# First layer's attention: scores of four heads into four banks, products of two heads in turn, the next sample's projections behind them

## The diff under test

TensorE's order in a step becomes: scores of all four heads (first keys of the four, then second keys of the four), each head in a bank of its own (1, 2, 4, 5); the variance products of the sample ahead; v and gate projections; q and k projections, which now wait for the decay products of heads 0 and 1, as they fill banks 1 and 2; outputs of heads 0 and 1 in turn, part by part, then of heads 2 and 3. On VectorE the four decay products come first in the step and the rotary products after the gate; the statistics of the newest sample come before the gated product og. The instructions are the same in number and size.

```diff
@@ -361,22 +361,50 @@
         rv = w_b[:, 0:16].rearrange("p (a n) -> p a n", a=2)
         rr = w_b[:, 16:32].rearrange("p (a n) -> p a n", a=2)
         rrw = w_b[:, 512:1024]
+        score_banks = [banks[k] for k in (1, 2, 4, 5)]
         LAG_A = 6
 
         def pe_a(pe):
+            def scores(b, p):
+                pe.wait_ge(SA["rotk"], SA.n("rotk", b + 1))
+                pe.wait_ge(SA["m"], SA.n("m", b * H0))
+                for key in range(NT):
+                    q = slice(key * 128, T)
+                    to = slice(0, T) if key == 0 else slice(T, S_LEN)
+                    for h in range(H0):
+                        r = slice(h * DK0, (h + 1) * DK0)
+                        ins = nc.tensor.matmul(score_banks[h][:, to], qk[r, p, 1, key * 128:(key + 1) * 128],
+                                               qk[r, p, 0, q], start=True, stop=True, tile_position=(h * DK0, 0))
+                        if key == NT - 1:
+                            ins.then_inc(SA["s"], 1)
+
+            def outputs(b, p, pair):
+                pe.wait_ge(SA["m"], SA.n("m", b * H0 + 2 * pair + 2))
+                if pair == 0:
+                    pe.wait_ge(SA["v"], SA.n("v", b + 1))
+                    pe.wait_ge(SA["os"], SA.n("os", b))
+                for part in range(3):
+                    for c in range(2):
+                        h = 2 * pair + c
+                        o = banks[6][c * 64:(c + 1) * 64, pair * T:(pair + 1) * T]
+                        v = vt[:, p, :, h * DV0:(h + 1) * DV0]
+                        where = (0, c * 64)
+                        if part == 0:
+                            ins = nc.tensor.matmul(o[:, 0:128], v[:, 0, :], AT[:, h, 0:128], start=True, stop=True,
+                                                   tile_position=where)
+                        elif part == 1:
+                            ins = nc.tensor.matmul(o[:, 128:256], v[:, 0, :], AT[:, h, 128:256], start=True,
+                                                   stop=False, tile_position=where)
+                        else:
+                            ins = nc.tensor.matmul(o[:, 128:256], v[:, 1, :], AT[:, h, T:S_LEN], start=False,
+                                                   stop=True, tile_position=where)
+                            ins.then_inc(SA["av"], 1)
+
             def step(s):
                 if s.i == 2:
                     pe.wait_ge(prep, 1)
-                if s.live(2):
-                    b, p = s.b(2), s.p(2)
-                    pe.wait_ge(LA["h"], LA.n("h", b + 1))
-                    pe.wait_ge(SA["rot"], SA.n("rot", b * 2))
-                    for k, (w, ws) in enumerate((("wq", "wqs"), ("wk", "wks"))):
-                        nc.tensor.matmul(banks[1][:, k * T:(k + 1) * T], col(PACK_A, pa, w), hT[:, p, :],
-                                         start=True, stop=True)
-                        ins = nc.tensor.matmul(banks[2][:, k * T:(k + 1) * T], col(PACK_A, pa, ws), hT[:, p, :],
-                                               start=True, stop=True)
-                    ins.then_inc(SA["qk"], 1)
+                if s.live(3):
+                    scores(s.b(3), s.p(3))
                 if s.live(4):
                     b = s.b(4)
                     pe.wait_ge(SA["sq"], SA.n("sq", b + 1))
@@ -389,6 +417,7 @@
                     ins.then_inc(SA["vr"], 1)
                 if s.live(2):
                     b, p = s.b(2), s.p(2)
+                    pe.wait_ge(LA["h"], LA.n("h", b + 1))
                     pe.wait_ge(SA["y"], SA.n("y", b - 3))
                     for t in range(NT):
                         ins = nc.tensor.matmul(banks[3][:, t * 256:(t + 1) * 256], hT[:, p, t * 128:(t + 1) * 128],
@@ -399,42 +428,17 @@
                         ins = nc.tensor.matmul(banks[0][:, c * T:(c + 1) * T], wg, hT[:, p, :],
                                                start=True, stop=True)
                     ins.then_inc(SA["gt_mm"], 1)
+                    pe.wait_ge(SA["m"], SA.n("m", (b - 1) * H0 + 2))
+                    pe.wait_ge(SA["rot"], SA.n("rot", b * 2))
+                    for k, (w, ws) in enumerate((("wq", "wqs"), ("wk", "wks"))):
+                        nc.tensor.matmul(banks[1][:, k * T:(k + 1) * T], col(PACK_A, pa, w), hT[:, p, :],
+                                         start=True, stop=True)
+                        ins = nc.tensor.matmul(banks[2][:, k * T:(k + 1) * T], col(PACK_A, pa, ws), hT[:, p, :],
+                                               start=True, stop=True)
+                    ins.then_inc(SA["qk"], 1)
                 if s.live(3):
-                    b, p = s.b(3), s.p(3)
-                    pe.wait_ge(SA["rotk"], SA.n("rotk", b + 1))
-                    pe.wait_ge(SA["v"], SA.n("v", b + 1))
-
-                    def scores(h):
-                        pe.wait_ge(SA["m"], SA.n("m", b * H0 + h - 1))
-                        r = slice(h * DK0, (h + 1) * DK0)
-                        bank = banks[4 + h % 2]
-                        nc.tensor.matmul(bank[:, 0:T], qk[r, p, 1, 0:128], qk[r, p, 0, :],
-                                         start=True, stop=True, tile_position=(h * DK0, 0))
-                        nc.tensor.matmul(bank[:, T:S_LEN], qk[r, p, 1, 128:256], qk[r, p, 0, 128:256],
-                                         start=True, stop=True, tile_position=(h * DK0, 0)).then_inc(SA["s"], 1)
-
-                    def outputs(h):
-                        pe.wait_ge(SA["m"], SA.n("m", b * H0 + h + 1))
-                        if h == 0:
-                            pe.wait_ge(SA["os"], SA.n("os", b))
-                        o = banks[6][(h % 2) * 64:(h % 2) * 64 + 64, (h // 2) * T:(h // 2) * T + T]
-                        v = vt[:, p, :, h * DV0:(h + 1) * DV0]
-                        where = (0, (h % 2) * 64)
-                        nc.tensor.matmul(o[:, 0:128], v[:, 0, :], AT[:, h, 0:128], start=True, stop=True,
-                                         tile_position=where)
-                        nc.tensor.matmul(o[:, 128:256], v[:, 0, :], AT[:, h, 128:256], start=True, stop=False,
-                                         tile_position=where)
-                        nc.tensor.matmul(o[:, 128:256], v[:, 1, :], AT[:, h, T:S_LEN], start=False, stop=True,
-                                         tile_position=where).then_inc(SA["av"], 1)
-
-                    scores(0)
-                    scores(1)
-                    outputs(0)
-                    scores(2)
-                    outputs(1)
-                    scores(3)
-                    outputs(2)
-                    outputs(3)
+                    outputs(s.b(3), s.p(3), 0)
+                    outputs(s.b(3), s.p(3), 1)
                 if s.live(1):
                     pe.wait_ge(SA["sg"], SA.n("sg", s.b(1)))
                     norm_transpose(pe, LA, 0, s.b(1), s.p(1), banks[0])
@@ -533,8 +537,11 @@
                     b = s.b(3)
                     dve.wait_ge(SA["s"], SA.n("s", b * H0 + h + 1))
                     dve.wait_ge(SA["av"], SA.n("av", (b - 1) * H0 + h + 1))
-                    nc.vector.tensor_tensor(out=AT[:, h, :], in0=banks[4 + h % 2][:, 0:S_LEN], in1=decA[:, h, :],
+                    nc.vector.tensor_tensor(out=AT[:, h, :], in0=score_banks[h][:, 0:S_LEN], in1=decA[:, h, :],
                                             op=ALU.mult).then_inc(SA["m"], 1)
+                if s.live(3):
+                    for h in range(H0):
+                        decayed(h)
                 if s.live(4):
                     b, p = s.b(4), s.p(4)
                     dve.wait_ge(SA["os"], SA.n("os", b + 1))
@@ -548,25 +555,23 @@
                     norm_apply(dve, LA, 0, s.b(1), s.p(1), X)
                 if s.live(2):
                     b, p = s.b(2), s.p(2)
+                    dve.wait_ge(SA["th"], SA.n("th", b + 1))
+                    dve.wait_ge(SA["u"], SA.n("u", b - 1))
+                    nc.vector.scalar_tensor_tensor(out=sg_a[:, p, :], in0=th_a[:, p, :], scalar=1.0,
+                                                   in1=banks[0][:, :], op0=ALU.add, op1=ALU.mult)\
+                        .then_inc(SA["sg"], 1)
+                if s.live(2):
+                    b, p = s.b(2), s.p(2)
                     dve.wait_ge(SA["qk"], SA.n("qk", b + 1))
                     dve.wait_ge(SA["rotk"], SA.n("rotk", b - 1))
                     nc.vector.tensor_tensor(out=t12[:, p, 0, :], in0=banks[1][:, :], in1=cosA,
                                             op=ALU.mult).then_inc(SA["rot"], 1)
                     nc.vector.tensor_tensor(out=t12[:, p, 1, :], in0=banks[2][:, :], in1=sinA,
                                             op=ALU.mult).then_inc(SA["rot"], 1)
-                if s.live(3):
-                    decayed(0)
-                    decayed(1)
-                if s.live(2):
-                    b, p = s.b(2), s.p(2)
-                    dve.wait_ge(SA["th"], SA.n("th", b + 1))
```

(15 more changed lines are left out.)

## The program it belongs to

```python
def _L0_attn_ref(x, Wq, Wk, Wv, Wg, Wo, gnorm_w):
    q = (x @ Wq.T).reshape(B, T, H, HEAD_K)
    k = (x @ Wk.T).reshape(B, T, H, HEAD_K)
    v = (x @ Wv.T).reshape(B, T, H, HEAD_V)
    g = (x @ Wg.T).reshape(B, T, H, HEAD_V)
    q, k = _apply_rotary(q, k)
    q = q * HEAD_K ** (-0.5)
    gamma = 1.0 - jnp.exp2(-5.0 - jnp.arange(H, dtype=jnp.float32))
    o = _chunk_retention(q, k, v, gamma)   # per head: (q k^T * gamma^(i-j), i >= j) @ v
    var = jnp.mean(o * o, axis=-1, keepdims=True)
    o = o * jax.lax.rsqrt(var + EPS) * gnorm_w
    o = o * (g * jax.nn.sigmoid(g))
    return o.reshape(B, T, H * HEAD_V) @ Wo.T
```

## Where the time went without the edit

| whole span | PE | PEld | DVE | ACT | POOL |
|---|---|---|---|---|---|
| busy us | 1284.8 | 1121.4 | 1040.2 | 998.6 | 517.0 |
| share | 90% | 78% | 72% | 70% | 36% |

### Its profile

One profiled execution on the slowest core, in us unless ns is written; L12 is line 12 of the kernel. 1 busy time (PEld: TensorE's weight loads), 2 busy tenths in 40 slices (PEclk: granted clock), 3 DMA queues, 4 the chain that ended last, 5 costly groups with the idle time before them and its releaser, 6 DMA issues.

```text
span 1435.1 us, 31473 instructions
## 1 busy us (share of the span) xinstructions
PE 1284.8 (90%) x9376; PEld 1121.4 (78%) x9376; DVE 1040.2 (72%) x3073; ACT 998.6 (70%) x2787; POOL 517.0 (36%) x741
## 2 busy tenths in 40 slices
PE   5999996799999999999976889999985899899997
PEld 3777775699999999999974677887774666678886
DVE  4555554577777777777868889998886788676775
ACT  1222222699999999999964777888873888666665
POOL 1333332153233233332345433222225564144555
PEclk8999996799999999999997999999997999999999
DMA  7000000200000000000000000000000000000001
GB/s 269 2 6 5 5 6 4 114 3 3 4 3 2 4 2 2 2 2 5 3 9 23 14 13 8 2 3 7 6 9 27 19 17 9 2 12 12 23 12 30
DMA packets 23643, 25.21 MB, mean 18 GB/s; under 512 B 2016, under 2 KB 22496, under 8 KB 23152
## 3 DMA queue, kind: packets, MB, share of 16 engines
q1 hardware_dynamic: 23536, 23.91, 5.3%
HBM read 21.70 MB, written 2.20 MB: 17 GB/s over the span
## 4 chain that ended last, share of the span: by engine, by line
PE 28%; DVE 12%; issue 6%; ACT 5%; POOL 1%; DVEq 0%; DMA 0%; POOLq 0%; ACTq 0%
PE bank L263 4%; PE bank L1070 4%; PE bank L264 3%; PE bank L1439 3%; PE bank L265 3%; DVE w_d L1566 2%; PE bank L1003 2%; PE bank L1015 1%; DVE st L290 1%; PE bank L1026 1%; ACT w_a L1457 1%; DVE xn L327 1%; PE bank L335 1%; PE bank L1080 1%; DVE w_d L1170 1%
## 5 line engine op out<-in xcount | busy, mean ns | idle before, releaser
L817 ACT ACTIVATE w_ab<-bank,pb 128x256 f32<-128x256 f32 x512 | 259.4, 507 | 17.2 <-PE bank L265 15.4
L908 DVE TENSOR_TENSOR lo_b<-w_ab,hi_b 128x512 fp32r<-128x512 f32 x256 | 185.5, 725 | 111.0 <-ACT hi_b L818 107.8
L818 ACT ACTIVATE hi_b<-bank,pb 128x256 fp32r<-128x256 f32 x512 | 261.8, 511 | 0.0
L925 POOL TENSOR_TENSOR sT<-sT,w_b 128x256 f32<-128x256 f32 x112 | 103.4, 923 | 259.3 <-DVE w_b L843 259.1
L263 PE MATMUL bank<-xp_hi,w_hi 128*128 128x256 f32 x512 | 167.4, 327 | 6.7 <-ACT hi_b L818 6.0
L311 POOL TENSOR_TENSOR ve<-mv,epsilons 128x2 f32<-128x2 f32 x128 | 34.2, 267 | 325.5 <-DVE mv L294 325.3
L263 PE MATMUL bank<-hi_b,w_hi 128*128 128x256 f32 x512 | 143.3, 280 | 0.3 <-DVE lo_b L908 0.3
L265 PE MATMUL bank<-xp_hi,w_lo 128*128 128x256 f32 x512 | 143.3, 280 | 0.0
L264 PE MATMUL bank<-xp_lo,w_hi 128*128 128x256 f32 x512 | 143.2, 280 | 0.0
L265 PE MATMUL bank<-hi_b,w_lo 128*128 128x256 f32 x512 | 142.9, 279 | 0.0
L264 PE MATMUL bank<-lo_b,w_hi 128*128 128x256 f32 x512 | 142.9, 279 | 0.0
(11 more groups left out here) (246 smaller groups left out, 3764.9 us busy)
## 6 DMA issues: line engine op xcount, KB each, us to landing
pw<-in_pw SPq DMA_DIRECT2D x1, 4096.0 KB, 15.1
gate<-modrow SPq DMA_DIRECT2D x64, 64.0 KB, 2.8
modb<-modrow SPq DMA_DIRECT2D x32, 128.0 KB, 2.9
X<-in_x SPq DMA_DIRECT2D x4, 512.0 KB, 10.8
out<-X SPq DMA_DIRECT2D x8, 256.0 KB, 2.7
pd<-in_pd SPq DMA_DIRECT2D x1, 1993.0 KB, 10.0
pa<-in_pa SPq DMA_DIRECT2D x1, 1921.5 KB, 10.1
pc<-in_pc SPq DMA_DIRECT2D x2, 773.5 KB, 5.1
```

The lines of the kernel that those rows point to most:

```text
L817: nc.scalar.activation(r_b[:, k % 2, x], src, ACT.Relu, bias=bias)
L818: ins = nc.scalar.activation(hi_b[:, k % 4, x], src, ACT.Relu, bias=bias)
L908: nc.vector.tensor_tensor(out=lo_b[:, k % 4, :], in0=r_b[:, k % 2, :], in1=hi_b[:, k % 4, :].bitcast(fp32), op=ALU.subtract).then_inc(SB[" ...
L925: nc.gpsimd.tensor_tensor(out=sT[:, p, :], in0=sT[:, p, :], in1=gated_b[:, e % 2, :], op=ALU.add).then_inc(SB["s"], 1)
```

## Timing with the edit

Faster: a run takes 4.2% less time than it did.

The changed kernel took 1374.8 us (median of 4 runs, 1369.3 to 1376.5) against 1433.9 us before: a ratio of 0.958 (95% interval 0.955 to 0.961), 59 us less. The prediction had 1398 us with a range of 1386 to 1415: the right way, but much too small.

The account below looks back on a forecast made before the run. TensorE was taken to bound stage A; savings of 0.74 us (stall), 0.7 (scores) and 1.0 (outputs) made 2.4 us a step, 39 us for 16 samples, 36 after fill and drain: 1398 us, range 1386 to 1415.

Parts of the forecast that it names:

- the wait of 0.74 us: Stage A, before head 0's outputs: TensorE's stall until VectorE's first decay product, 0.74 us a step, would be filled by the projections.
- TensorE bounds stage A: Stage A: TensorE sets the pace, busy 28 to 29 of 30 us, with one step taking 12.61 us.
- the scores' term: Stage A, scores of four heads: from about 2.6 us to 1.9 us for sixteen instructions, 0.7 us saved a step.
- the outputs' term: Stage A, outputs of four heads: about 3.2 us before, 1.1 us a pair after, 1.0 us saved a step.
- heads overlap because they are alternated: Stage C's column tiles, taken as alternated, run at about 0.11 us an instruction of 256 columns; basis for stage A's outputs.
- VectorE's chain: Stage A, loop from scores through decay products, gate, rotary products and GpSimd's sum to next scores: about 9.2 us, under TensorE's 10.2.
- The other side: Stage A: no overlap at 128 columns, late rotary products delay next scores; step 13 us, 1440 us; slower 0.04.

## Looking back

### Why the prediction was wrong

**The main cause.** When heads work on different tiles of TensorE (each on 32 rows of its own for the scores, on 64 columns of its own for the outputs), a group of them takes as long as one head, if nothing stands or waits between them. The scores took 0.84 us for one head, 0.85 for two and 0.87 for four; the outputs 0.80 us for one head and 0.80 for two. Before, each step had three groups of scores (heads 0 and 1, then 2, then 3) and four of outputs, as a decay product or other matmuls stood between; after, it has one group of scores and one run of outputs. Scores went from about 2.6 to 0.87 us, outputs from 3.2 to 1.46 us, and the wait of 0.74 us went too. That makes 4.2 us; the other matmuls of a step took 0.2 us more (6.24 against 6.04), and the step fell by 3.9, from a mean of 12.5 to 8.57 us, or 63 us over 16 samples, where the medians show 59. With the scores split into two groups of two heads a step at full clock took 0.93 us more (1398.3 us in all); with only the outputs of the four heads set apart the kernel took 1408.0 us at an unchanged clock; with every head set apart from the others and all else as in the changed kernel it took 1491.0 us. Of that last loss, the groups and the changes of tile shape are an estimated three fifths and a lower granted clock two fifths.

**Right: TensorE bounds stage A, and the gain is a shorter TensorE step.** TensorE was busy 56.5 of 60 us before and 60.0 of 60 after, and all of the gain lies ahead of the second stage's first transpose (247.6 us before, 180.8 after).

**Right: the wait of 0.74 us for the first decay product goes,** as the projections fill it. With the outputs put ahead of the projections, waits of about 0.2 us came back twice a step and one of 1.43 us for GpSimd's sum, and the kernel took 1407.5 us.

**Wrong: the scores' term, 0.7 us a step, measured 1.7.** This is the step that failed most. The prediction took the price of one more score instruction, 0.11 us, from the second layer's attention, where 8 took 1.14 us, and so had 1.9 us for the 16 instructions here; they took 0.87, 0.054 each. (1.14 and eight times 0.11 make 2.0, so the sum was off by 0.1 as well.) The price was wrong in two ways. It is for 256 columns, and half of the 16 have 128; at half the price for those the sum gives an estimated 1.6 us. And there are only two heads of 64 rows there, so two tiles; here the heads have 32 rows, so four tiles, which is the other 0.7 us. A price per instruction doesn't carry over to another number of tiles or columns. What does is the length of one tile's own sequence, here 0.84 us, and the kernel before showed it: from first start to last end head 2's scores alone took 0.92 us, and heads 0 and 1 together 0.93. The prediction read those two as overlapping "a little"; they overlapped in full. The Trainium skill, "TensorE: Matmul & The Clock Gate", Part 3: Packing small matmuls, section "Measured speedup vs the span model", gives 3.07x for four row tiles of 32 rows at 512 columns. By that the four heads at 0.84 us would take an estimated 1.1 us; the trace has 0.87, and the measurement decides.

**Wrong: the outputs' term, 1.0 us a step, measured 1.75.** The prediction hedged between 0.8 and 1.6 us a pair and took 1.1. A pair took 0.80 with the change of tile shape behind it, and two pairs in one run 1.46. For one head it named 0.84 us, the figure of the scores; the outputs of one head took 0.80 (124.28 to 125.08), and its 3.2 us for four fit that.

**Wrong: that heads overlap because they are alternated.** The prediction took the second layer's heads to be alternated; they are written one head after the other, and overlap all the same. With heads of the first layer written one after another, in four banks and without anything between, the kernel took 1378.2 us, against 1374.8, which is within the spread of the runs. In the kernel before, TensorE took up the second head's instructions while those of the first, earlier in the program, had yet to start: two first instructions of heads 0 and 1, 478 ns each, together covered 0.49 us, and all four first-key instructions of both heads started before head 0's second-key ones (123.15 us), which stand ahead of head 1's in the program. The Trainium skill, "TensorE: Matmul & The Clock Gate", section "The mechanism", says that matmuls start and end strictly in program order; these rows show otherwise for matmuls on different tiles.

**Right by luck: VectorE's chain does not bind.** It was reckoned at 9.2 us a step against 10.2 of TensorE. Had it been 9.2 us, it would have set the pace of a step of 8.57; the step held because both figures were too high. The chain's was too high at its start: from the first score matmul to the first decay product it had 1.5 us, and the trace has 0.95 (113.61 to 114.56 us), as the scores got shorter. GpSimd's sum for the next scores ended at 121.85 us and those began at 122.18, so 0.3 us of a step of 8.57 was to spare: little, but TensorE did not wait for it.

**Why the parts don't add.** With pairs of heads overlapped, but two banks and the projections in their old place, the kernel took 1439.6 us, 0.4% more than before: TensorE waited 1.10 us twice a step, and the granted clock from 90 to 150 us was 0.89, not 1.00. A step at full clock was 11.7 us against 12.5, so an estimated 13 us would have been left of the overlap, and the clock took them. With banks and order as changed, but no two heads overlapped, the kernel was slower than before (1491.0 us), and at full clock its step would still be an estimated 13.7 us. Neither half gained by itself.

**The other side.** The way to a slower kernel was that 128 columns would not overlap, that late rotary products would hold up the next scores, and that a step would take 13 us. Heads overlap at 128 columns (outputs of two heads in 0.80 us), and the sum of the rotary products came 0.3 us early.

### What to carry to other kernels

Count groups, not matmuls: instructions on different tiles of TensorE that stand in one run with all their inputs ready cost what one tile's own sequence costs, and every wait or full-array matmul between them starts a new group. All tiles of a group had sequences of one length here; unequal ones were not measured. The heads on row tiles had a bank each, and whether they need it was not measured; the outputs of two heads, on column tiles, overlapped in one bank. Take the price from one group of the same kernel, and the number of groups from its waits. Then look for other work to cover the group's consumers, since a shorter group alone only waits earlier.

### What the runs showed of the hardware that was not expected

- A change of tile shape costs. An output of 128 columns follows the one before it in 0.11 us; across the change of shape at the end of the outputs it was about 0.2 us to the next start. That agrees with the Trainium skill, "TensorEngine Tiling (Array Packing)", section "Key Properties", by which a change of tiling mode drains TensorE.
- The granted clock fell where the profile shows TensorE never idle. With every head apart it was busy 60.00 of 60 us and was granted 0.80 in the mean: 1.00 from 100 to 103 us, 0.50 (1.2 GHz) from 104 to 110, after scores of one head at a time in turn with variance matmuls of 2 columns. With the scores in two groups of two heads it was granted 0.91 from 130 to 150 us, busy 20.00 of 20. The changed kernel, as busy, was granted 1.00. A step with more groups can thus cost more than its groups: 23 us for the two groups where 15 were counted. What in these steps lowers the clock was not separated.
